# An LSTM on one core: one TensorE loop over groups of four steps, three of four h slots streamed, the projection in 32-column strips

### Which function is being tuned?

```
# x: (8, 256, 256), h0 = cond: (8, 256), Wx, Wh: (256, 1024), b: (1024)
xW = einsum('ntd,dk->ntk', x, Wx) + b
c = 0; h = h0
for t in range(256):
    a = xW[:, t] + h @ Wh              # (8, 1024): i, f, o, g of 256 columns each
    i, f, o = sigmoid(a[:, :256]), sigmoid(a[:, 256:512]), sigmoid(a[:, 512:768])
    g = tanh(a[:, 768:])
    c = f * c + i * g
    h = o * tanh(c)
    hs[:, t] = h
out = x + hs
```

### What does the change do?

- A matmul of the recurrence streams three of the four slots of h (24 columns): slots 0 to 2 in three steps out of four, slots 1 to 3 in the step whose newest h lies in slot 3. The result is written to the matching 24 columns.
- The TensorE loop is one loop over 64 groups of four steps. Its counter advances by 16, the semaphores it is compared with are raised by 4 a step or 16 a group. In front of a step's matmuls stands one wait, for the first chunk of h; the wait for the seed stands behind the matmuls of the step before. The second chunk of h is waited for after 18 matmuls, where it was 20.
- The projection works in windows of four steps: from the resident weights, in matmuls of 32 weight columns and 32 streamed columns, 24, 24 and 16 of them behind the second, third and fourth step of a group. One VectorE instruction a window adds the bias. Behind the first step lie the transposes of the hidden history and of the input rows of a window. The gains of the gates go into the transposes (x times 2) and into the weights of g.
- VectorE forms c once, in SBUF, and ScalarE's tanh reads it there.
- x for the residual and the output pass through a ring of four windows, loaded and stored one window at a time; the weight pieces are no longer loaded again.

The core of the diff:

```diff
-    BLOCK = P // N
-    NBLK = T // BLOCK
 
     BODY = 4
-    TURNS = BLOCK // BODY
+    NW = T // BODY
     W = BODY * N
-
-    LEAD = 2
-    FIRST = BLOCK + LEAD
+    STREAMED = 3
+
+    TICK = 16 // BODY
+
+    RING = 4
     STEP = 3 * 3 * N
...
+    PIECES = [(I, 0), (F, 0), (G, 0), (I, 1), (F, 1), (G, 1), (O, 0), (O, 1)]
+    THIRD = {I: 0, F: 1, G: 2}
...
-        y_last = sb("y_last", [W, D])
+        x_first = sb("x_first", [2 * W, D])
+        x_rows = sb("x_rows", [W, D])
+        xT_first = sb("xT_first", [P, NC, 2 * W])
+        xT = sb("xT", [P, NC, W])
+        xproj = [sb(f"xproj{i}", [P, BODY, STEP]) for i in range(2)]
+
+        y = sb("y", [NC * W, RING, P])
         h = sb("h", [P, NC, BODY, N])
-        hist = sb("hist", [P, NC, BLOCK, N])
+        hist = sb("hist", [P, NC, W])
...
+            def load_rows(w):
+                w = min(w, NW - 1)
+                sp.dma_start(x_rows[:, :], x_steps[BODY * w:BODY * (w + 1)]).then_inc(x_rows_loaded, 16)
+
+            def load_y(w):
+                r, turn = w % RING, w // RING
+                if turn:
+                    sp.wait_ge(y_stored[r], 16 * NC * turn)
+                for c in range(NC):
+                    sp.dma_start(y[W * c:W * (c + 1), r, :], window_rows(x_steps, w, c)).then_inc(y_loaded[r], 16)
+
+            def store(w):
+                sp.wait_ge(y_ready, w + 1)
+                for c in range(NC):
+                    sp.dma_start(window_rows(out_steps, w, c), y[W * c:W * (c + 1), w % RING, :]
+                                 ).then_inc(y_stored[w % RING], 16)
...
-                        sp.dma_start(out_steps[BLOCK * (k - 1) - BODY:BLOCK * k - BODY], y[:, k - 1, :]
-                                     ).then_inc(y_stored, 16)
-            sp.wait_ge(y_ready, NBLK)
-            sp.dma_start(out_steps[T - BLOCK - BODY:T - BODY], y[:, NBLK - 1, :]).then_inc(y_stored, 16)
-            sp.wait_ge(y_ready, NBLK + 1)
-            sp.dma_start(out_steps[T - BODY:T], y_last[:, :]).then_inc(y_stored, 16)
-            sp.wait_ge(y_stored, 16 * (NBLK + 1))
+            load_rows(2)
+            load_y(0)
+            for i in range(NW):
+                sp.wait_ge(x_turned, i + 1)
+                if i + 1 < NW:
+                    load_rows(i + 3)
+                if i > 1:
+                    store(i - 2)
+                if i + 1 < NW:
...
+            nc.gpsimd.memset(twice[:, :], 0.0).then_inc(ident_set, 1)
+            pool.wait_ge(ident_set, 3)
+            nc.gpsimd.affine_select(out=twice[:, :], in_=twice[:, :], compare_op=ALU.not_equal, fill=2.0,
+                                    base=0, pattern=[[-1, 2 * W]], channel_multiplier=1).then_inc(ident_set, 1)
...
             def seed(t):
 
-                if t < LEAD:
-                    act.wait_ge(xproj_ready, NM)
-                elif (t - LEAD) % BLOCK == 0:
-                    act.wait_ge(xproj_ready, NM * ((t - LEAD) // BLOCK + 1))
+                if t % BODY == 0:
+                    act.wait_ge(xproj_ready, t // BODY + 1)
                 at = N * ((t - 1) % BODY)
                 nc.scalar.copy(gates_ps[:, t % 2, :, 0:3 * W].rearrange("p r (g w) -> p r g w", w=W)[:, :, :, at:at + N],
-                               projected(t).rearrange("p (r g n) -> p r g n", r=3, g=3)).then_inc(gates_seeded, 1)
-
-            def keep_h(group):
-                for c in range(NC):
-                    act.wait_ge(h_ready[c], BODY * (group + 1) + 1)
-                if group % TURNS == TURNS - 1:
-                    act.wait_ge(h_turned, group // TURNS + 1)
-                at = BODY * ((group + 1) % TURNS)
-                nc.scalar.copy(hist[:, :, at:at + BODY, :].rearrange("p c t n -> p c (t n)"),
-                               h[:, :, :, :].rearrange("p c t n -> p c (t n)")).then_inc(hist_ready, 1)
-
+                               xproj[t // BODY % 2][:, t % BODY, :].rearrange("p (r g n) -> p r g n", r=3, g=3)
+                               ).then_inc(gates_seeded, TICK)
+
...
-                    nc.scalar.activation(tanh_c[:, c, :], c_ps(t, c), ACT.Tanh, scale=0.5).then_inc(tanh_c_done[c], 1)
+                    nc.scalar.activation(tanh_c[:, c, :], gates[:, (t + 1) % 2, c, 3 * N:4 * N], ACT.Tanh, scale=0.5
+                                         ).then_inc(tanh_c_done[c], 1)
+            keep_h(NW - 1)
...
+            def copy_proj(w, ps, width, at):
+                nc.vector.tensor_tensor(xproj[w % 2][:, :, 0:NM * N].rearrange("p t (m n) -> p m t n", n=N),
+                                        ps[:, 0:NM * width].rearrange("p (m w) -> p m w", w=width)[:, :, at:at + W]
+                                        .rearrange("p m (t n) -> p m t n", n=N),
+                                        bias[:, :].unsqueeze(2).unsqueeze(3).to_broadcast([P, NM, BODY, N]), ALU.add
+                                        ).then_inc(xproj_ready, 1)
+
+            def add_x(w):
+                dve.wait_ge(h_turned, w + 2)
+                dve.wait_ge(y_loaded[w % RING], 16 * NC * (w // RING + 1))
+                nc.vector.scalar_tensor_tensor(out=y[:, w % RING, :], in0=turned_h(), scalar=0.5, in1=y[:, w % RING, :],
+                                               op0=ALU.mult, op1=ALU.add).then_inc(y_ready, 1)
...
 
                 def new_c(c):
                     dve.wait_ge(products_done[c], t + 1)
-                    add_up(c, c_ps(t, c)).then_inc(c_ready[c], 1)
-
-                def keep_c(c):
-                    add_up(c, gates[:, (t + 1) % 2, c, 3 * N:4 * N]).then_inc(c_kept, 1)
+                    nc.vector.scalar_tensor_tensor(out=gates[:, (t + 1) % 2, c, 3 * N:4 * N], in0=products[:, c, N:2 * N],
+                                                   scalar=0.5, in1=products[:, c, 0:N], op0=ALU.mult, op1=ALU.add
+                                                   ).then_inc(c_ready[c], 1)
 
                 def hidden(c):
                     dve.wait_ge(tanh_c_done[c], t + 1)
                     nc.vector.scalar_tensor_tensor(out=h[:, c, t % BODY, :], in0=tanh_o[:, c, :], scalar=1.0,
                                                    in1=tanh_c[:, c, :], op0=ALU.add, op1=ALU.mult
-                                                   ).then_inc(h_ready[c], 1)
+                                                   ).then_inc(h_ready[c], TICK)
 
                 multiply(0)
                 new_c(0)
                 multiply(1)
-                keep_c(0)
                 new_c(1)
                 hidden(0)
-                keep_c(1)
                 hidden(1)
...
+                nc.vector.tensor_scalar(wx[:, c, G * HID:4 * HID], wx[:, c, G * HID:4 * HID], 2.0, None, ALU.mult
+                                        ).then_inc(wx_scaled, 1)
...
+            for m, (q, c) in enumerate(PIECES):
+                at = NC * N + NC * q + c
+                nc.vector.tensor_scalar(bias[:, m:m + 1], turn_ps[:, at:at + 1], 4.0 if q == G else 2.0, None, ALU.mult
+                                        ).then_inc(bias_set, 1)
...
+            dve.wait_ge(bias_set, NM)
+            dve.wait_ge(proj_done, 1)
+            for w in range(2):
+                copy_proj(w, proj_ps, 2 * W, W * w)
+            dve.wait_ge(zeros_set, 4)
+
+            for i in range(NW):
+                for s in range(BODY):
+                    step(BODY * i + s)
+                    if s == 0:
+                        dve.wait_ge(x_turned, i + 1)
+                        nc.vector.tensor_copy(xT[:, :, :].rearrange("p c r -> p (c r)"), turned_x()).then_inc(xT_ready, 16)
+                    if s == 2 and i:
+                        add_x(i - 1)
+                    if s == 3:
+                        dve.wait_ge(proj_done, i + 2)
+                        copy_proj(i + 2, proj_ps, W, 0)
+            add_x(NW - 1)
...
         def _(pe):
+            def turn_h():
+                for c in range(NC):
+                    last = nc.tensor.matmul(turned_h()[W * c:W * (c + 1), :], hist[:, c, :], ident[:, :],
+                                            start=True, stop=True, skip_group_check=True)
+                last.then_inc(h_turned, 1)
+
             def turn_x():
                 for c in range(NC):
-                    last = nc.tensor.transpose(turn_ps[:, P * c:P * (c + 1)], x_rows[:, P * c:P * (c + 1)], ident[:, :])
+                    for j in range(NJ):
+                        last = nc.tensor.matmul(turned_x()[U * j:U * (j + 1), W * c:W * (c + 1)],
+                                                x_rows[:, P * c + U * j:P * c + U * (j + 1)], twice[0:W, 0:W],
+                                                start=True, stop=True, skip_group_check=True)
                 last.then_inc(x_turned, 1)
 
-            def turn_h():
-                for c in range(NC):
-                    last = nc.tensor.transpose(turn_ps[:, H_AT + P * c:H_AT + P * (c + 1)],
-                                               hist[:, c, :, :].rearrange("p t n -> p (t n)"), ident[:, :])
```

(171 more changed lines are left out.)

100 lines of the change are left out of this document (28 added, 72 removed).

### What did one profiled run look like?

The page is one execution under the profiler, slowest core; times in us unless marked ns, Lnnn a source line. Parts: engine busy times, 40 slices in busy tenths (PEclk is TensorE's granted clock), DMA queues, the critical chain, the costliest instruction groups (busy, mean ns, idle before and its releaser), DMA issues.

```text
span 546.2 us, 72152 instructions
## 1 busy us (share of the span) xinstructions
PE 476.9 (87%) x33419; PEld 416.6 (76%) x33419; DVE 312.9 (57%) x2239; ACT 255.2 (47%) x1600; POOL 0.7 (0%) x6
## 2 busy tenths in 40 slices
PE   8688888988888888888898888888988898889886
PEld 7577777777777777777777777777777777777775
DVE  1455556556565565656556565565556555655655
ACT  0145444444544454444544454455454544444443
POOL 0000000000000000000000000000000000000000
PEclk8779999999999999999999999999999999999999
DMA  8311111111111111111111111111111111111110
GB/s 257 105 35 34 41 39 44 44 35 39 43 44 43 29 53 34 43 40 43 44 33 53 31 44 44 41 43 34 46 41 39 43 35 48 34 43 43 38 43 22
DMA packets 44673, 25.76 MB, mean 47 GB/s; under 512 B 4972, under 2 KB 44124, under 8 KB 44636
## 3 DMA queue, kind: packets, MB, share of 16 engines
q1 hardware_dynamic: 44204, 23.85, 15.5%
q10 hardware_dynamic: 432, 1.57, 0.8%
HBM read 23.31 MB, written 2.10 MB: 47 GB/s over the span
## 4 chain that ended last, share of the span: by engine, by line
PE 56%; DVE 25%; issue 10%; ACT 7%; DMA 1%; SPq 0%; DVEq 0%
PE gates_ps L340 46%; DVE gates_ps L246 9%; DVE products L253 8%; PE proj_ps L371 7%; ACT gates L214 6%; DVE h L266 5%; DVE gates L246 2%; DMA b_in<-in_L_cond_b_dram 1%; PE turn_ps L328 1%; PE turn_ps L333 1%; DVE xproj L231 0%; ACT tanh_c L220 0%; PE gates_ps L403 0%; ACT tanh_o L217 0%; PE gates_ps L377 0%
## 5 line engine op out<-in xcount | busy, mean ns | idle before, releaser
L340 PEld LDWEIGHTS gates_ps<-h,wh 128*32 128x32 f32 x32768 | 320.9, 109 | 93.6 <-issue 79.5
L340 PE MATMUL gates_ps<-h,wh 128*32 128x32 f32 x32768 | 342.9, 199 | 50.7 <-DVE h L266 40.5
L253 DVE SCALAR_TENSOR_TENSOR products<-gates 128x16 f32<-128x16 f32 x512 | 89.2, 174 | 199.6 <-ACT gates L214 199.3
L214 ACT ACTIVATE gates<-gates_ps 128x24 f32<-128x24 f32 x512 | 97.6, 191 | 208.4 <-PE gates_ps L340 184.7
L371 PE MATMUL proj_ps<-xT,wx_piece 128*128 128x128 f32 x512 | 125.6, 328 | 10.4 <-issue 10.3
L220 ACT ACTIVATE tanh_c<-gates_ps 128x8 f32<-128x8 f32 x512 | 88.9, 175 | 23.2
L371 PEld LDWEIGHTS proj_ps<-xT,wx_piece 128*128 128x128 f32 x512 | 76.9, 189 | 26.4 <-issue 17.2
L246 DVE SCALAR_TENSOR_TENSOR gates_ps<-products 128x8 f32<-128x8 f32 x512 | 89.4, 175 | 8.8
L266 DVE SCALAR_TENSOR_TENSOR h<-tanh_o,tanh_c 128x8 f32<-128x8 f32 x512 | 85.4, 167 | 8.8 <-ACT tanh_c L220 0.7
L246 DVE SCALAR_TENSOR_TENSOR gates<-products 128x8 f32<-128x8 f32 x512 | 81.2, 159 | 0.0
L217 ACT ACTIVATE tanh_o<-gates_ps 128x16 f32<-128x16 f32 x256 | 46.9, 183 | 28.2 <-PE gates_ps L340 3.5
(11 more groups left out here) (41 smaller groups left out, 27.3 us busy)
## 6 DMA issues: line engine op xcount, KB each, us to landing
wx_piece<-in_L_cond_Wx_dram SPq DMA_DIRECT2D x256, 64.0 KB, 1.9
y<-in_x_dram SPq DMA_DIRECT2D x15, 128.0 KB
out_dram<-y SPq DMA_DIRECT2D x15, 128.0 KB
x_rows<-in_x_dram SPq DMA_DIRECT2D x14, 128.0 KB
wx<-in_L_cond_Wx_dram ACTq DMA_DIRECT2D x2, 512.0 KB, 4.6
wh<-in_L_cond_Wh_dram ACTq DMA_DIRECT2D x1, 512.0 KB, 6.7
wh<-in_L_cond_Wh_dram SPq DMA_DIRECT2D x1, 512.0 KB, 6.9
x_rows<-in_x_dram SPq DMA_DIRECT2D x3, 112.0 KB
```

What stands on the lines that cost most here:

```text
L214: nc.scalar.activation(gates[:, t % 2, c, 0:3 * N].rearrange("p (g n) -> p g n", n=N), preact(t, c, 3), ACT.Tanh, scale=0.25).then_inc(tan ...
L253: nc.vector.scalar_tensor_tensor(out=products[:, c, :], in0=g[:, 0:2 * N], scalar=1.0, in1=g[:, 2 * N:4 * N], op0=ALU.add, op1=ALU.mult).t ...
L340: last = nc.tensor.matmul(gates_ps[U * j:U * (j + 1), s % 2, part, W * third:W * (third + 1)], wh[:, c, col:col + U], h[:, c, :, :].rearra ...
```

### How long did it take before?

| what | value |
|---|---|
| measured time, median of 3 runs | 546.12 us (546.03 to 547.73) |
| the profiled execution: its time, its span | 548.15 us, 546.2 us |
| TensorE busy (matmul; weight loads) | 476.9 us (87%); 416.6 us (76%) |
| VectorE busy, ScalarE busy | 312.9 us (57%), 255.2 us (47%) |
| chain that ended last, by engine | PE 56%, DVE 25%, issue 10%, ACT 7% |
| recurrent matmuls (L340), mean of a record | 32768 records, 199 ns |

### What was expected?

The prediction took one step's recurrent chain, TensorE to ScalarE to VectorE and back, as the bound. From 546 us it took 64 x 0.53 for the steps and 7 for block ends, giving 505 us, range 492 to 528.

### Did it help?

Run time went up by 8.1%.

The changed kernel takes 591.43 us (589.6 to 592.41) against 546.5 us for the kernel before in the same comparison: a ratio of 1.0815, 95% interval 1.078 to 1.0849. It is 45 us slower; the prediction had 505 us.

The account below looks back on a forecast made before the run.

Parts of the forecast that it names:

- the step's gain: Recurrent step: estimated at 1.84 us, four with the loop's turn 7.45 us, where four took 7.93 before.
- the sum: Whole kernel: 546 - 64 x 0.53 - 7 = 505 us, with start and end about even.
- A record is cheaper with 24 columns: TensorE's recurrence matmuls: about 8.6 ns a record in place of 10.2, so 128 records drop by about 0.2 us.
- A formula of loaded columns plus twice the streamed ones: TensorE's cost of a record: 416 and 96 units fitted two measured rows, giving 80 units for 24 columns.
- the other case: TensorE's recurrence: records cost issue and not columns, so only block ends and some waits go; about 530 us, no chance given.
- The first gates come 0.15 us earlier: Start of a step's ScalarE work: first gates need 60 records in place of 64, coming about 0.15 us earlier.
- Dropping the second cell update clears VectorE's queue: VectorE in each step: without the second cell update its queue is clear; no size of its own.
- The projection and the transposes fit into the gap: TensorE behind a step's matmuls: projection, about 0.5 us, and transposes fit a gap of about 0.7 us before next h.
- The block ends leave the chain: Transposes at each block's end leave the chain: 16 times about 0.45 us, or 7 us.
- The slower way that the prediction named: TensorE's longer loop body no longer stays near; two 1.36 us gaps a turn give about 680 us; slower overall 0.08.

### Why was the prediction wrong?

**The main cause.** The change moves x and the output one window of four steps at a time, five small DMAs a group, and each of them holds up TensorE's stream of matmuls, 0.9 to 1.0 us after it is issued, for a time that costs the chain 0.15 to 0.17 us on average. With the five taken out of the loop (most of the output is then not stored) and every matmul kept, the changed kernel took 545.45 us in place of 591.43: 46 us, which is the whole loss of 45. With one of five kept it took 556.76, and four such loads added to the kernel before, for nothing, made 573.72 of 547.05. Of the 86 us between the forecast of 505 and the measured time these DMAs are 46; the other 40 were missing without them too, and lie in the step's gain, below.

**The DMAs had no term in the sum.** This is the step that turned the sign. The prediction counted matmuls, waits and vector instructions; of the loads and stores of the windows it said nothing, and so put them at nothing without a reason. No matmul of the slow steps waits for them. They cost the time of an engine that does not take part in them. The kernel before had shown it. It loads 128 input rows and stores 128 output rows once in 16 steps. The two steps out of 16 around these issues last 2.08 and 2.10 us, where an undisturbed step lasts 1.98 (medians over the run, from a step's first VectorE product to the next's). In 26 of 30 cases TensorE's records are cut about 0.9 us after the issue; the other four took 0.88 to 0.91 us to issue, and their steps lasted 2.18 to 2.19 us. One of them in its timeline, an output store beside a weight load:

```profile
297.15 0.33 SPq L136 DMA_DIRECT2D wx_piece<-in_L_cond_Wx_dram  x1
...
297.32 1.40 PE L340 MATMUL gates_ps<-h,wh 128*32 128x32 f32 x128 [0.20 <-DVE h L266]
297.52 0.59 SPq L166 DMA_DIRECT2D out_dram<-y  x1
...
299.40 1.34 PE L340 MATMUL gates_ps<-h,wh 128*32 128x32 f32 x128 [0.27 <-DVE h L266]
```

From 297.32 to 299.40 are 2.08 us; at 298.43, 0.91 us after the store's issue, two records start 73 ns apart.

**A record is cheaper with 24 columns, 0.2 us a step: wrong.** A formula of loaded columns plus twice the streamed ones fitted two rows and was carried to a third size. With 8, 24 and 32 columns streamed, a group took 8.75, 8.80 and 8.84 us at full clock. 128 records take 1.33 us with 24 columns and took 1.31 with 32, and so the output gate's tanh came 1.40 us in, where it came 1.38 in, and not 0.2 us earlier. The prediction named the other case, that a record costs its issue and not its columns, and gave it 530 us; without the DMAs the kernel took 545.45. The sum also has a slip: it takes 0.53 us off each four steps, where its own figures, 7.93 and 7.45, differ by 0.48; with that it comes to 508 us.

**The first gates come 0.15 us earlier, from 60 records in place of 64: wrong.** They come 0.79 us in, as before. The 60th record starts 0.53 us after the first, where the 64th did at 0.54.

**Dropping the second cell update clears VectorE's queue: given back.** The update went, but h now comes 0.10 us after its tanh ends, where it came 0.03 us after it. The semaphore of h is raised by 4 in the new count, and a separate semaphore instruction of 21 ns stands in front of h. With the raise by 1 that instruction was gone and the kernel took 579.34 us, 12 less. On TensorE's side the single wait did save: its first record starts 0.05 us after h ends in place of 0.15. The two nearly cancel, so an undisturbed step takes 2.01 us where it took 1.98.

**The projection and the transposes fit into the gap: right.** Without the DMAs, 48 records of the projection took 0.62 us and ended before the next h was ready, and all four steps took 2.00 to 2.01 us. Leaving the projection out altogether won nothing: its groups took 8.80 us at full clock as well.

**The block ends leave the chain, 7 us: right in size, and used up.** In the kernel before a step across a block end took 2.42 us where an undisturbed one took 1.98; 16 times 0.44 is 7 us. But four steps with no DMA now take 8.06 us on average, where four undisturbed steps took 7.90, and 64 times 0.16 is 10 us. With the block ends and its own loads and stores the kernel before took 8.09 us for four steps. So the rest of the change came out about even: 0.9973 of before, interval 0.9943 to 1.0003.

**The slower way that the prediction named was another one.** Code that is loaded again in each turn does happen: with the body twice as long the kernel took 1357.15 us, and the instruction queue moved 6.28 MB (at a granted clock of 0.51). In the changed kernel it moved 0.10 MB, so this is not what made it slow.

What stays open is how a DMA holds up TensorE. The matmuls of those steps read nothing that the DMAs write, and they wait for none of their semaphores; nor is it a matter of DMA in general, as the next part tells. The number of rows alone is not the cause: the kernel before's loads and stores of 128 rows were followed by the same cut. Nor is the queue alone: its weight loads come from SyncE too, and no cut follows them. What the DMAs with a cut have in common is that they take the rows of x or of the output in the order of time and batch, and that their issue takes 0.54 us or more, where a weight load's takes 0.33. Which of these matters was not tried.

### What carries over to other kernels?

Count what runs beside the critical engine as well as what runs in front of it: before splitting a transfer into one per loop turn, look in the trace for a step with such a transfer and one without, and compare the same engine's rows in both. Where a step is slow with no wait named, put the distance between single records beside the times at which other queues issue something; equal delays point at a suspect, which a run without those issues can then test. And a cost formula that fits two sizes should be tried at the size that is to be used, above all where it carries the whole gain.

### What did the runs show of the hardware?

- A window DMA of 32 rows (16 or 32 KB), issued from SyncE, is followed 0.86 to 1.03 us later by a cut in TensorE's stream of records, of 73 to 239 ns in the group that was read record by record. It begins before that DMA's packets show (input rows issued at 305.23 us, the cut at 306.14, their first packet at 306.62).
- The kernel before issues a 64 KB load of 128 weight rows in almost every step, and no such cut follows it. Its issue takes 0.33 us and shows 144 packets; a window DMA of 16 KB takes 0.64 to 0.65 us to issue and shows 36. The kernel before's loads and stores of 128 rows of x and the output take mostly 0.54 to 0.60 us to issue, and the cut follows them about 0.9 us later.
- With 8 streamed columns in the whole loop TensorE's records cover 54.97 of 60 us at a granted clock of 1.00 (2.4 GHz), and the clock fell to 0.50 (1.2 GHz) later, first for 157 us; a group then took 10.5 us in place of 8.75.
- A vector instruction that raises a semaphore by 4 came with a separate instruction for its wait; with a raise by 1 it came without, and the step was 0.07 us shorter (2.01 to 1.94).
